# Token-major copies by DMA, rotary halves in banks of their own, joint weights inside a turn, and new orders on every engine

## The chip, the cores and the metric

The kernel runs on 1 core of a Trainium2 chip. A time is the device's microseconds for one execution. TensorE multiplies, VectorE, ScalarE and GpSimd work on elements, SyncE (SP) only issues DMAs.

## The reference

Two branches run on the same normed input of 4 x 512 tokens with 128 features and are added to it. The first is a small attention in which the 16 heads of one token attend to each other. The second, which takes nearly all the time, is a stack of six layers of windowed attention and a feed-forward part:

```
for i in range(6):
    t = shift_tokens(x)                    # features 64..127 come from the token before
    q, k, v = t @ Wqkv[i]                  # 16 heads of 64
    q, k = l2norm(q) * qs, l2norm(k) * ks
    q, k = rotary(q, scale), rotary(k, 1 / scale)     # rotate_half swaps the two 32-halves of a head
    out = softmax(mask(q @ k.T * 8)) @ v   # windows of 32 queries see 64 keys
    x = out @ Wo[i] + x
    t = shift_tokens(x)
    a, gate = layernorm(t, g, b) @ W1[i] + b1
    x = (a * gelu(gate)) @ W2[i] + b2 + x
y = x0 + attention_of_heads(norm(x0)) + x
```

Everything is float32.

## The kernel before, in words

The work is cut into 24 **units**, one batch row of 512 tokens in one layer. A unit has four **tiles** of 128 tokens. The program is unrolled: each engine runs `turn(k)` for v = -1 to 24, and in a turn it works on parts of three units. An `off` of 0 to 3 is a tile of this unit, 4 and 5 are the first tiles of the next, -1 and -2 the last tiles of the one before. In `turn` the order of each engine's work is written out by hand, and each engine works through its own queue in that order; semaphores tie them. Turns 1 to 16 each also carry one tile of the first attention (`latent`, `attention_qkv`, `attention_project`, `heads_to_features` and their partners on the other engines).

For one tile:

- `proj` (L382): four 128x512 products of the shifted tokens xsa with the query and key weights wqk, into banks 0 to 2 in rotation; a bank holds 8 heads of 64.
- ScalarE squares each bank into sq. VectorE `rotate` (L963, L968) multiplies the bank by the cosine table into rot (one instruction of 512) and its swapped halves by the sine table into ms (two of 256). ms has two buffers, by tile.
- VectorE sums the squares (`squared_norms`, L978) and takes reciprocal roots (`norms`, L987 and L852 to L858). GpSimd adds ms to rot (`join`, L1179) and scales by the norm (`scale`, L1189).
- TensorE transposes rot (`to_features`, L409), ScalarE copies it to qT and kT, and `local_scores` (L433, L439) writes the mask and 128 small products into banks 6 and 7, 64 records per half.
- VectorE subtracts the maximum (`shift_scores`, L1001, L1003), ScalarE takes exponents, VectorE sums them (`sum_probs`), GpSimd divides (`divide`, L1199), TensorE transposes (`probs_to_keys`, L455).
- `weigh_tokens` (L470) does not use v. It weighs the *tokens* of the two windows that a window of queries sees, so it needs copies of xsa with tokens on the partitions. The product of value weights and output weights per head, mh, is made once per layer (`build_m`, L622, copied by ScalarE in `copy_m`, L829). `attention_out` (L485) then applies mh to the weighed tokens yT, 16 products a unit.

The token-major copies are xd, 18 slots of 32 tokens apart, each 64 tokens long: `window_tokens` (L395) makes 18 transposes of 128 columns in six groups of three, and ScalarE copies each group (L693). With steps of 32 and length 64 every window finds its keys once on partitions 0 to 63 and once on 64 to 127.

The middle and the feed-forward part follow: `middle` (L1023) makes x1, `to_tokens` (L496), `stats` and `norm_tokens` on VectorE, `normed_to_features` (L506), `widen` (L522), `gated` (L1053), `narrow` (L534), `finish` (L1061).

Transposes, weighings, widenings and the like share banks 3 to 5 in a **ring**, `RING`, a list in the order in which TensorE takes them; `ring_take` waits until the bank's previous user has been read. `build_m` stands between turns, before the turn of a layer's second unit, and takes four places of its own, with bank 2 of the ring twice (`M_BANK = ((0, 2), (1, 2))`).

SP issues the input, then all loads of a layer one after another in `load_layer`: the rotary vectors, wqk (waits for the last projection of the layer before), the value and output weights, the feed-forward weights (wait for x_done of the layer before).

## Time and profile before

| | |
|---|---|
| median of 3 runs | 1825.93 us (1825.11 to 1830.78) |
| the profiled execution, its own time | 1836.49 us |
| its span | 1834.7 us, mean granted clock 0.976 |
| TensorE (PE) busy | 1724.7 us, 94% |
| VectorE (DVE) busy | 1550.4 us, 85% |
| GpSimd (POOL) busy | 1154.4 us, 63% |
| ScalarE (ACT) busy | 1091.1 us, 59% |
| DMA | 23.98 MB, mean 13 GB/s |

Busy time is the time in which an engine has at least one instruction under way. Matmuls overlap: what one costs is read from its start to the start of the next, not from its duration. A float32 matmul has two records in the trace, a transpose one. The profiled execution was 10.6 us slower than the median of the runs.

### The profile page before, as it was taken

The page shows a single profiled execution, that of the slowest core. Times are in us where ns is not written, and L with a number is a line of the kernel's source. Part 1 is how long each engine was busy: PE and PEld are TensorE (multiplying, and loading weights), DVE is VectorE, ACT ScalarE, POOL GpSimd, SP SyncE. Part 2 cuts the span into 40 slices and gives each one's busy share as a digit, 9 for nine tenths or more (in the row PEclk, how much of TensorE's full clock was granted, in tenths as well). Part 3 has the DMA queues.
Part 4 walks back from the last instruction along what each step waited for, and adds up shares of the span by engine and source line. Part 5 has one row for each costly group of instructions (what it writes and reads, how often), then busy time and mean ns, then how long its engine had stood idle before and what let it go on. Part 6 is the DMA issues. An engine that isn't in the chain of part 4 may idle for free.

```text
span 1834.7 us, 46707 instructions
## 1 busy us (share of the span) xinstructions
PE 1724.7 (94%) x19280; PEld 1015.4 (55%) x19280; DVE 1550.4 (85%) x3401; ACT 1091.1 (59%) x1936; POOL 1154.4 (63%) x543
## 2 busy tenths in 40 slices
PE   3899999999999999999999999999999999999986
PEld 1556555555555555556555555555555555555553
DVE  5989899989999888999897899998797797797752
ACT  1657557566576475665655657656566576576561
POOL 2776677666766766767666676685475575565540
PEclk8899999999999999999999999999999999999987
DMA  4000001000001000000100000100000010000001
GB/s 112 2 2 2 2 2 47 2 16 2 2 2 47 1 17 2 2 2 2 47 2 16 1 2 2 47 2 17 1 2 2 3 46 4 11 2 1 2 2 46
DMA packets 23059, 23.98 MB, mean 13 GB/s; under 512 B 2080, under 2 KB 20160, under 8 KB 22080
## 3 DMA queue, kind: packets, MB, share of 16 engines
q1 hardware_dynamic: 22848, 20.99, 4.0%
q8 instruction: 154, 2.52, 0.6%
q14 instruction: 57, 0.47, 0.1%
HBM read 19.93 MB, written 1.05 MB: 11 GB/s over the span
## 4 chain that ended last, share of the span: by engine, by line
PE 83%; DVE 11%; issue 3%; ACT 1%; DMA 1%; POOL 1%; POOLq 0%; DVEq 0%; SPq 0%; ACTq 0%
PE banks L485 18%; PE banks L382 17%; PE banks L470 12%; PE banks L409 7%; PE banks L522 7%; PE banks L439 7%; PE banks L455 4%; PE banks L534 4%; PE banks L395 2%; DVE oraw L941 2%; PE banks L433 1%; DVE ss L978 1%; DVE sm L1003 1%; DVE negm L1001 1%; DVE st L863 1%
## 5 line engine op out<-in xcount | busy, mean ns | idle before, releaser
L1189 POOL TENSOR_TENSOR rot<-rot,ny 128x1024 f32<-128x1024 f32 x192 | 365.3, 1903 | 298.5 <-DVE ny L858 288.2
L1179 POOL TENSOR_TENSOR rot<-rot,ms 128x1024 f32<-128x1024 f32 x192 | 453.8, 2363 | 65.2 <-DVE ms L968 65.2
L382 PE MATMUL banks<-wqk,xsa 128*128 128x512 f32 x768 | 409.3, 626 | 20.1 <-DMA wqk<-in_wqkv 13.3
L485 PE MATMUL banks<-yT,mh 128*128 128x512 f32 x768 | 351.0, 596 | 0.0
L963 DVE TENSOR_TENSOR rot<-banks,tab 128x512 f32<-128x512 f32 x384 | 260.0, 677 | 106.7 <-ACT sq L684 103.4
L729 ACT ACTIVATE yT<-banks 128x512 f32<-128x512 f32 x384 | 210.6, 594 | 182.1 <-PE banks L470 180.6
L1199 POOL TENSOR_TENSOR pn<-sm,rinv 128x1024 f32<-128x1024 f32 x96 | 182.7, 1903 | 210.7 <-DVE rinv L1015 210.7
L684 ACT ACTIVATE sq<-banks 128x512 f32<-128x512 f32 x384 | 229.3, 600 | 126.1 <-PE banks L382 126.1
L968 DVE TENSOR_TENSOR ms<-banks,tab 128x256 f32<-128x256 f32 x768 | 286.2, 414 | 0.0
L470 PE MATMUL banks<-pT,xd 64*128 64x256 f32 x1536 | 254.0, 411 | 4.6 <-issue 1.8
L409 PEld LDWEIGHTS banks<-consts,rot 128*128 128x128 f32 x1536 | 181.5, 142 | 111.9 <-issue 100.9
L470 PEld LDWEIGHTS banks<-pT,xd 64*128 64x128 f32 x1536 | 165.4, 191 | 117.9 <-issue 84.0
L978 DVE TENSOR_REDUCE ss<-sq 128x16 f32<-128x1024 f32 x192 | 228.9, 1202 | 1.9
L409 PE MATMUL banks<-consts,rot 128*128 128x128 f32 x1536 | 216.5, 276 | 4.0 <-POOL rot L1189 4.0
L485 PEld LDWEIGHTS banks<-yT,mh 128*128 128x128 f32 x768 | 139.5, 191 | 141.2 <-issue 141.2
L382 PEld LDWEIGHTS banks<-wqk,xsa 128*128 128x128 f32 x768 | 127.7, 194 | 120.1 <-issue 106.5
L439 PE MATMUL banks<-kT,qT 64*32 64x64 f32 x12288 | 161.9, 225 | 16.9 <-issue 16.9
L439 PEld LDWEIGHTS banks<-kT,qT 64*32 64x32 f32 x12288 | 133.0, 105 | 52.2 <-issue 52.2
L705 ACT ACTIVATE kT<-banks 128x512 f32<-128x512 f32 x192 | 111.5, 601 | 79.9 <-PE banks L409 79.8
L705 ACT ACTIVATE qT<-banks 128x512 f32<-128x512 f32 x192 | 114.7, 598 | 68.8 <-PE banks L409 68.8
L522 PE MATMUL banks<-xn,w_s 128*128 128x512 f32 (+1 forms) x288 | 140.2, 612 | 1.0 <-issue 1.0
L1013 DVE TENSOR_REDUCE prob_sum<-sm 128x16 f32<-128x1024 f32 x96 | 116.3, 1211 | 29.0 <-ACT sm L712 28.8
(105 smaller groups left out, 2100.6 us busy)
## 6 DMA issues: line engine op xcount, KB each, us to landing
wqk<-in_wqkv SPq DMA_DIRECT2D x6, 1024.0 KB, 5.1
wv_s<-in_wvt SPq DMA_DIRECT2D x6, 512.0 KB, 6.5
wo_s<-in_wo SPq DMA_DIRECT2D x6, 512.0 KB, 7.7
w_s<-in_w SPq DMA_DIRECT2D x6, 341.0 KB, 3.0
w_s<-in_w SPq DMA_DIRECT2D x6, 192.0 KB, 3.0
out<-rot SPq DMA_DIRECT2D x4, 256.0 KB, 2.5
qk_vec<-in_qks SPq DMA_DIRECT2D x6, 128.0 KB, 4.3
tab_base<-in_ftab SPq DMA_DIRECT2D x1, 512.0 KB, 3.4
```

The lines of the kernel that those rows point to most:

```text
L382: mm(ps[:, PROJ_BANK[i], :], xsa[:, c:c + P], wqk[:, n * 512:(n + 1) * 512], start=True, stop=True).then_inc(S["qk_full"], 1)
L409: last = tr(bank[:, j * P:(j + 1) * P], r[:, c * P:(c + 1) * P], ident)
L439: last = mm(ps[W * i:W * i + W, 6 + e, p * 2 * W:(p + 1) * 2 * W], qT[64 * e:64 * e + 64, t % 2, p, W * i:W * i + W], kT[64 * e:64 * e + 6 ...
L470: last = mm(bank[:, i * 256:(i + 1) * 256], xd[64 * e:64 * e + 64, t * WT + wi + 2 * (1 - e), :], pT[64 * e:64 * e + 64, :, W * wi:W * wi ...
L485: last = mm(ps[:, 7, :], mh[:, e, p, :], yT[:, e, p, :], start=(n == 0), stop=(n == 2 * PAIRS - 1))
L522: mm(bank[0:m, :], w1_s[:, c0:c0 + m], xnT, start=True, stop=True).then_inc(full, 1)
L684: fn(sq[:, heads, :].rearrange("p h e -> p (h e)"), ps[:, PROJ_BANK[off % TILES * 4 + n], :], ACT.Square).then_inc(S["sq_ready"], 1)
L963: nc.vector.tensor_tensor(rot[:, t % 2, heads, :], src, tab[:, 2 * s, t, :].unsqueeze(1).to_broadcast([P, 8, E]), ALU.mult)
L968: last = nc.vector.tensor_tensor(ms[:, t % 2, heads, o:o + E // 2], src[:, :, i:i + E // 2], tab[:, 2 * s + 1, t, o:o + E // 2].unsqueeze( ...
L978: nc.vector.tensor_reduce(ss[:, s * H:(s + 1) * H], sq[:, s * H:(s + 1) * H, :], AXX, ALU.add).then_inc(S["ss_ready"], 1)
L1179: g.tensor_tensor(rot[:, off % 2, heads, :], rot[:, off % 2, heads, :], ms[:, off % 2, heads, :], ALU.add).then_inc(S["join_done"], 1)
L1189: g.tensor_tensor(rot[:, off % 2, heads, :], rot[:, off % 2, heads, :], ny[:, off % 2, heads].unsqueeze(2).to_broadcast([P, H, E]), ALU.mu ...
```

## The change

- `xd` and `window_tokens` go. `token_major` makes four transposes of xsa per unit into one bank ("xt" in the ring), ScalarE copies it to x_tok, and SP moves it by ten DMAs (`move_tokens`) inside SBUF to x_win, which holds for each tile and window the 64 tokens on partitions 0 to 63 and again on 64 to 127. `weigh_tokens` waits for x_moved once a unit. xsa loses its padding.
- The columns of the query and key weights are reordered by the host so that a bank of `proj` holds one 32-half of 16 heads. `rotate` then issues two instructions of 16 x 32; one writes rot, the other the opposite half of ms. ms has one buffer; its writer waits for the join of the tile before. `squares` writes sq with a stride. The banks rotate by a plain modulo 3.
- `build_m` and `copy_m` become `build_joint` and `joint`, two groups half a turn apart in the turn of a layer's first unit, as members of the ring.
- SP's loads of a layer are spread over turns, as members of its own `turn`.
- rsin lies in prod instead of in a tile of its own.
- The orders of all engines are written anew.

The diff, cut to its core:

```diff
+MOVES = 10
 RING = (
     [("y", -2, i) for i in range(0, 4)] + [("t", 0, i) for i in range(0, 4)] + [("p", -1, i) for i in range(0, 2)]
...
+    + [("y", -1, i) for i in range(0, 4)] + [("xt", 0, 0)] + [("t", 1, i) for i in range(0, 2)]
+    + [("m", 0, i) for i in range(0, 2)] + [("t", 1, i) for i in range(2, 4)] + [("ln", -1, 0)]
...
-        xd = sbuf("xd", [P, XD_SLOTS, D])
+        x_tok = sbuf("x_tok", [P, TILES, D])
+        x_win = sbuf("x_win", [P, TILES, WT, D])
-        ms = sbuf("ms", [P, 2, 2 * H, E])
+        ms = sbuf("ms", [P, 2 * H, E])
...
+            def next_qk(k):
+                if k.unit(0) and k.unit(1) and k.unit(1)[1] == 0:
+                    load_qk(k.unit(1)[0])
...
+            def move_tokens(k, off):
+                if k.unit(off) is None:
+                    return
+                ring_emptied(sp, k, "y", off * TILES - 1, 2, 3)
+                ring_emptied(sp, k, "xt", off, 0)
+                for r in range(0, P, 2 * W):
+                    sp.dma_start(x_win[r:r + W, 1:TILES, 0, :], x_tok[P - W:P, 0:TILES - 1, :]).then_inc(S["x_moved"], 16)
+                    sp.dma_start(x_win[r + W:r + 2 * W, :, 0, :], x_tok[0:W, :, :]).then_inc(S["x_moved"], 16)
+                    for i in range(1, WT):
+                        sp.dma_start(x_win[r:r + 2 * W, :, i, :], x_tok[W * (i - 1):W * (i + 1), :, :]).then_inc(S["x_moved"], 16)
+            def turn(k):
+                next_rotary(k)
+                move_tokens(k, 0)
+                next_qk(k)
+                next_joint(k)
+                next_ffn(k)
...
+                    wait(pe, S["prod_ready"], g * 4 + n - 2)
+                    mm(ps[:, (g * 4 + n) % 3, :], xsa[:, c:c + P], wqk[:, n * 512:(n + 1) * 512], start=True, stop=True).then_inc(S["qk_full"], 1)
+            def token_major(k, off):
+                pe.wait_ge(S["xsa_ready"], k.v + off + 1)
+                bank, full = ring_take(k, ("xt", off, 0))
+                for t in range(TILES):
+                    last = tr(bank[:, t * P:(t + 1) * P], xsa[:, t * P:(t + 1) * P], ident)
...
+                if k0 == 0 and t == 0:
+                    pe.wait_ge(S["x_moved"], (k.v + off // TILES + 1) * (MOVES * 16))
```

TensorE's new order (in this and the next two the removed lines are left out):

```diff
             def turn(k):
                 weigh_tokens(k, -2, 0, 2)
+                proj(k, 1, 1, 2)
                 weigh_tokens(k, -2, 2, 4)
                 to_features(k, 0, 0, 1)
+                proj(k, 1, 2, 3)
                 latent(k)
                 proj(k, 1, 3, 4)
+                to_features(k, 0, 1, 4)
                 attention_qkv(k)
                 proj(k, 2, 0, 1)
                 probs_to_keys(k, -1, 0, 2)
                 local_scores(k, 0, 0)
+                weigh_tokens(k, -1, 0, 2)
                 local_scores(k, 0, 1)
                 proj(k, 2, 1, 2)
                 weigh_tokens(k, -1, 2, 4)
+                proj(k, 2, 2, 3)
+                token_major(k, 0)
+                attention_out(k, 0, 8)
+                proj(k, 2, 3, 4)
+                attention_out(k, 8, 12)
                 to_features(k, 1, 0, 1)
+                attention_out(k, 12, 13)
                 to_features(k, 1, 1, 2)
                 proj(k, 3, 0, 1)
                 attention_out(k, 13, 16)
+                build_joint(k, 0)
+                to_features(k, 1, 2, 3)
                 proj(k, 3, 1, 2)
+                to_features(k, 1, 3, 4)
+                proj(k, 3, 2, 3)
+                to_tokens(k)
+                probs_to_keys(k, 0, 0, 2)
                 local_scores(k, 1, 0)
                 local_scores(k, 1, 1)
+                weigh_tokens(k, 0, 0, 2)
                 to_features(k, 2, 0, 1)
                 proj(k, 3, 3, 4)
+                to_features(k, 2, 1, 4)
+                weigh_tokens(k, 0, 2, 4)
                 heads_to_features(k)
                 local_scores(k, 2, 0)
+                local_scores(k, 2, 1)
                 normed_to_features(k)
                 proj(k, 4, 0, 1)
+                build_joint(k, 1)
+                proj(k, 4, 1, 2)
                 probs_to_keys(k, 1, 0, 2)
...
                 local_scores(k, 3, 0)
                 local_scores(k, 3, 1)
```

rotate:

```diff
-                nc.vector.tensor_tensor(rot[:, t % 2, heads, :], src,
-                                        tab[:, 2 * s, t, :].unsqueeze(1).to_broadcast([P, 8, E]), ALU.mult)
...
+                src = ps[:, (g * 4 + n) % 3, :].rearrange("p (h e) -> p h e", e=E // 2)
+                nc.vector.tensor_tensor(rot[:, t % 2, heads, here:here + E // 2], src, table(0, here), ALU.mult)
+                wait(dve, S["join_done"], (g - 1) * 2 + s + 1)
+                nc.vector.tensor_tensor(ms[:, heads, there:there + E // 2], src, table(1, there), ALU.mult).then_inc(S["prod_ready"], 1)
```

The first half of VectorE's new order:

```diff
             def turn(k):
                 rotate(k, 1, 2)
                 attention_bias(k)
+                rotate(k, 1, 3)
                 attention_rotate(k)
+                squared_norms(k, 1, 0)
                 squared_norms(k, 1, 1)
+                shift_scores(k, 0)
                 rotate(k, 2, 0)
                 norms(k, 1)
                 attention_scores(k)
+                squared_norms(k, 2, 0)
                 rotate(k, 2, 1)
                 rotate(k, 2, 2)
+                rotate(k, 2, 3)
+                attention_sums(k)
                 sum_probs(k, 0)
                 squared_norms(k, 2, 1)
                 rotate(k, 3, 0)
                 middle(k)
                 norms(k, 2)
+                rotate(k, 3, 1)
                 squared_norms(k, 3, 0)
+                stats(k)
                 shift_scores(k, 1)
                 attention_weigh(k)
                 norm_tokens(k)
                 sum_probs(k, 1)
...
```

GpSimd's new order:

```diff
             def turn(k):
+                join(k, 1, 1)
                 attention_products(k)
                 scale(k, 1, 0)
+                scale(k, 1, 1)
                 join(k, 2, 0)
+                attention_values(k)
                 divide(k, 0)
                 scale(k, 2, 0)
                 join(k, 2, 1)
                 scale(k, 2, 1)
                 divide(k, 1)
                 join(k, 3, 0)
                 next_tables(k)
                 scale(k, 3, 0)
                 join(k, 3, 1)
+                join(k, 4, 0)
                 scale(k, 3, 1)
                 divide(k, 2)
                 scale(k, 4, 0)
+                join(k, 4, 1)
+                scale(k, 4, 1)
+                divide(k, 3)
+                join(k, 5, 0)
```

## Rows read from the trace of the kernel before

**Rows 1.** The page: span, engines' busy time, shares of the chain

```profile
span 1834.7 us, 46707 instructions
...
PE 1724.7 (94%) x19280; PEld 1015.4 (55%) x19280; DVE 1550.4 (85%) x3401; ACT 1091.1 (59%) x1936; POOL 1154.4 (63%) x543
...
PE 83%; DVE 11%; issue 3%; ACT 1%; DMA 1%; POOL 1%; POOLq 0%; DVEq 0%; SPq 0%; ACTq 0%
```

**Rows 2.** Windows: stretch, length, busy us (instructions) by engine, clock, DMA share, GB/s

```profile
263.69:335.20 71.51, 70.29 (x799) 41.26 (x798) 67.17 (x144) 45.22 (x81) 53.05 (x26) 1.00 0.11 31
1302.09:1370.06 67.97, 67.89 (x791) 40.17 (x789) 57.50 (x130) 44.14 (x77) 41.05 (x21) 1.00 0.01 2
```

**Rows 3.** Timeline of TensorE in one turn: start, us, line, what

```profile
704.44 0.49 PE L395 MATMUL banks<-consts,xsa 128*128 128x128 f32 x3
704.77 1.02 PE L485 MATMUL banks<-yT,mh 128*128 128x512 f32 x2
...
724.15 0.49 PE L395 MATMUL banks<-consts,xsa 128*128 128x128 f32 x3
724.57 0.86 PE L439 MATMUL banks<-kT,qT 64*32 64x64 f32 x64
725.36 0.55 PE L395 MATMUL banks<-consts,xsa 128*128 128x128 f32 x3
725.74 0.60 PE L409 MATMUL banks<-consts,rot 128*128 128x128 f32 x4
726.18 0.60 PE L455 MATMUL banks<-consts,pn 128*128 128x128 f32 x4
...
756.73 0.55 PE L395 MATMUL banks<-consts,xsa 128*128 128x128 f32 x3
757.20 0.81 PE L439 MATMUL banks<-kT,qT 64*32 64x64 f32 x58
...
770.88 1.48 PE L439 MATMUL banks<-kT,qT 64*32 64x64 f32 x128
772.29 1.14 PE L470 MATMUL banks<-pT,xd 64*128 64x256 f32 x8
```

**Rows 4.** SP's timeline at the start, and DMA issues: KB each, us to landing

```profile
4.18 0.43 SPq L294 DMA_DIRECT2D avs<-in_avec  x1
...
7.02 0.43 SPq L294 DMA_DIRECT2D wout_s<-in_wout  x1
...
wqk<-in_wqkv SPq DMA_DIRECT2D x6, 1024.0 KB, 5.1
...
wup_s<-in_wup SPq DMA_DIRECT2D x1, 32.0 KB, 2.9
...
xtok<-in_x SPq DMA_DIRECT2D x1, 0.5 KB, 6.4
```

**Rows 5.** Timeline of TensorE: a turn that holds a build of joint weights

```profile
335.20 7.03 PE L485 MATMUL banks<-yT,mh 128*128 128x512 f32 x16
...
390.88 1.16 PE L622 MATMUL banks<-wo_s,wv_s 64*128 64x128 f32 x16 [1.26 <-ACT mh L829]
...
411.02 7.03 PE L485 MATMUL banks<-yT,mh 128*128 128x512 f32 x16
```

**Rows 6.** Timeline of VectorE: one rotate and what follows it

```profile
710.52 0.69 DVE L963 TENSOR_TENSOR rot<-banks,tab 128x512 f32<-128x512 f32 x1
711.13 0.74 DVE L968 TENSOR_TENSOR ms<-banks,tab 128x256 f32<-128x256 f32 x2
711.79 1.21 DVE L978 TENSOR_REDUCE ss<-sq 128x16 f32<-128x1024 f32 x1
```

**Rows 7.** Timelines of VectorE and TensorE: x1, and the wait for on

```profile
720.77 0.69 DVE L1023 TENSOR_TENSOR x<-banks,xT 128x512 f32<-128x512 f32 x1
...
732.20 0.33 PE L357 MATMUL banks<-consts,on 128*128 128x128 f32 x1 [1.00 <-DVE on L942]
```

**Rows 8.** Timeline of TensorE: a stop without a releaser

```profile
884.68 0.33 PE L439 MATMUL banks<-kT,qT 64*32 64x64 f32 x11 [3.31 <-issue]
```

More of the change, by code:

```diff
@@ L487, in attention_out, with build_joint @@
                     last.then_inc(S["attn_full"], 1)
+            def build_joint(k, j):
+                if k.unit(0) is None or k.unit(0)[1]:
+                    return
+                if j == 0:
+                    pe.wait_ge(S["mw_loaded"], k.unit(0)[0] * 32 + 32)
+                taken = [ring_take(k, ("m", 0, 2 * j + e)) for e in range(2)]
+                for i in range(4):
+                    p = 4 * j + i
+                    for e, (bank, full) in enumerate(taken):
+                        last = mm(bank[:, i * D:(i + 1) * D], wv_s[64 * e:64 * e + 64, p, :], wo_s[64 * e:64 * e + 64, p, :],
+                                  start=True, stop=True)
+                        if i == 3:
+                            last.then_inc(full, 1)
             def to_tokens(k):
@@ L1113, in turn @@
                 shift_scores(k, 3)
-            run_turns(dve, turn, lambda k, l: None)
+                rotate(k, 5, 0)
+                sum_probs(k, 3)
+                rotate(k, 5, 1)
+            run_turns(turn)
             dve.wait_ge(S["x_done"], B + L * B)
```

376 lines of the change are left out of this document (145 added, 231 removed).

## The prediction

> **What bounds the kernel now.** Start with the page's engine lines and its chain [rows 1]: TensorE is busy 94% of a span of 1834.7 us and holds 83% of the chain that ended last; VectorE is busy 85% and holds 11%. So two engines are near the bound, and what must be read is one turn (one of 24 units of 512 tokens), not the whole. A turn can be measured from one long run of output matmuls (L485 x16) to the next. The windows [rows 2] show two kinds: a turn that also carries a tile of the first attention, 71.51 us with TensorE busy 70.29 and VectorE 67.17; and a later one without it, 67.97 us with TensorE 67.89 and VectorE 57.50. The reader is to see that TensorE never rests in either, that in the first kind VectorE has only 4.3 us to spare, and that ScalarE (45.2) and GpSimd (53.1) are far from it. The first attention has 16 tiles, so 16 turns are of the first kind and 8 of the second. Whatever is taken out of TensorE's queue shortens a turn one for one, down to VectorE's floor.
>
> **1. Token-major copies (the xd groups).** Before, each unit makes six groups of three 128x128 transposes (L395), each copied by ScalarE. What one costs is read from start to start in TensorE's timeline [rows 3], since durations overlap: 704.44 to 704.77 is 0.33 us among plain work (a second such group 0.32), 724.15 to 724.57 is 0.42, 725.36 to 725.74 is 0.38, and inside the scores of tile 3, 756.73 to 757.20, 0.47 (the sixth, 2.6 us on, likewise). Sum 0.33 + 0.32 + 0.42 + 0.38 + 0.47 + 0.47 = 2.39 us. After, one group of four transposes does it; four cost 725.74 to 726.18, 0.44 us. Net 1.95 us a unit, 24 times: **-46.8 us**. Bounds: 14 transposes fewer at 0.11 each, 1.54 us (-37), if every crossing returns elsewhere; all of 2.39 (-57) at most. ScalarE loses five copies; it has 26 us to spare, so they are worth nothing.
>
> **2. The ten moves.** SP now issues ten SBUF-to-SBUF DMAs per unit. For each half of the partitions they are 32 x 3, 32 x 4 and three times 64 x 4 rows of 512 B, 992 packets; both halves 1984, 1.02 MB. The trace has no such move, so it is bounded. Seven loads in a row were issued 0.47 us apart, 4.18 to 7.02, and landed some 3 us after their issue [rows 4], so they overlap: ten need 10 x 0.47 + 3 = 8 us. The input load, 2048 packets of 512 B, landed 6.4 us after issue. Together, taken one behind the other, some 8 to 14 us; I take 10. The cover: they are issued about 1 us into the output matmuls (ScalarE copies x_tok out right after the four transposes) and first wanted by weigh_tokens(k, 0, 0, 2). Between lie 16 output matmuls (13.8 us at 0.86 for a pair of records), three projections (2.6), transposes (1.8), to_tokens (0.4), probs_to_keys (0.9), scores of tile 1 (0.33 + 1.41): 21 us. So the moves are hidden: **0**. Without cover they would cost 10 us a turn. Queued behind them on SP are only weight loads. The next layer's wqk waits for the last projection of this one and lands in 5.1 us; until proj(4, 0) the new order leaves transposes (1.3), a weighing (1.1), scores (1.7) and transposes (0.4), 4.5 us: short by 0.4 to 1 in five layers, **+2**. In the turn of 71.51 us the DMA share was already 0.11 (weights of a layer), and TensorE lost nothing by it.
> The Trainium skill speaks against it: SBUF — State Buffer says that a transfer over 64 partitions reaches only eight of sixteen ports, measured 196 GB/s (Door 1: The DMA port swizzle), that two transfers on the two halves serialize ("Can I just issue two DMAs to hit both halves?"), and that each pays about 2 us fixed (The DMA setup-cost knee). By the bandwidth alone 1.02 MB needs 5.2 us; if the fixed part too came ten times one after another, an estimate from this page is 25 us, 4 too late a turn, and the sum would be about 96 us worse. No row has an SBUF-to-SBUF move to tell; the overlapping loads speak for the first.
>
> **3. Order of the scores.** A tile's scores in one piece take 1.41 us (770.88 to 772.29), in two pieces 0.79 each (724.57 to 725.36) [rows 3]. Before, tiles 1, 2 and 3 are cut in two; after, only tile 0 is, around a weighing. 2 x 0.17 = 0.34 us. Stretches that use 64 rows of the array fall from 13 to 9 a turn; three of the four crossings saved are already in step 1, the fourth is worth about 0.1 (0.42 against 0.33). 0.44 x 24: **-11 us** (0 to -24).
>
> **4. Joint weights.** Before, they are built between turns; the turn from 335.20 to 411.02 holds a build and takes 75.8, 4.3 more than its neighbour, of which TensorE waits 1.26 for its banks to be copied (the second group reuses bank 2) [rows 5]. The 32 matmul pairs stay. After, two groups lie half a turn apart, on banks of the common ring. I credit the wait and a little of the joining: 1.4 us, six times, **-8** (-4 to -12).
>
> **5. Rotary parts in banks of their own.** The weights' columns are laid so that one bank holds one half of each of 16 heads. rotate then issues two instructions of 512 instead of one of 512 and two of 256; start to start these take 0.61 (710.52 to 711.13) and, both halves, 0.66 (711.13 to 711.79) [rows 6]. A wide one twice, 1.22, against 1.27: 0.05 x 16, 0.8 us of VectorE a turn. Bounds: 0 (a strided write slower by as much) to 1.5 (were a wide one 0.59, at its best in the turn). ScalarE's squares now write with a stride; at 0.60 they have room. GpSimd's joins move no other data. ms has one buffer instead of two, so the second product of (tile, s) waits for the join of the tile before. Following the queues, each join comes at least 3 us ahead of that product; the tightest is rotate(4, 2) behind scale(3, 0) and join(3, 1), 4.3 us of GpSimd under 5.0 of VectorE. **0** (0 to +1 us a turn, if GpSimd is late: queued behind a waiting rotate are norms and scores, for which scale and TensorE wait).
>
> **6. The wait for `on`, and VectorE's floor.** In the first kind of turn TensorE waits 1.0 us at the transpose of `on` [rows 7]: from the end of the output matmuls (720.77, where x1 is made) to `on` (TensorE goes on at 732.20) VectorE does x1, norms, squared norms, rotate, scores, statistics and the sums of `oraw` without a gap, 11.4 us. The new order keeps these same operations between the same points and puts about as much TensorE work beside them (one weighing more, window groups fewer), so I keep this wait; the next late thing is proj(4, 1), which needs rotate(3, 2). TensorE's pace would be 71.5 - 1.95 - 0.44 = 69.1 us; VectorE's busy time falls to 67.2 - 0.8 = 66.4, 96% of that instead of 94%. For waits on this tighter engine I charge 0.3 us in 16 turns, **+5** (0 to +30).
>
> **7. Clock and instruction fetch.** After a stop the granted clock falls to 1.2 GHz for 3.4 us or more; before, a stop of 3.31 us with no releaser stands at 884.68 [rows 8], and the like elsewhere. Neither the program's length nor its starts and ends change much: **0** (-7 to +10).
>
> **Sum.** -46.8 + 2 - 11 - 8 + 5 = -59, with the 0 terms; I round to -60. The profiled execution took 1836.49 us (1834.7 of span and 1.8 around it), so its successor would be 1776. The median of the runs shown is 1825.93, 10.6 lower; the forecast there is **1766 us**, 3.3% faster.
>
> **Rivals.**
> A. The stalls go as well. The new orders may leave TensorE only its work and VectorE only its own: the first kind at 67.1 us (VectorE's 66.4 and unavoidable gaps), the second at 66: 16 x 4.4 + 8 x 2 + 8 = 94, **1731**. For it: TensorE is idle for 110 us of the span [rows 1]. Against: much of that is the fill and the end, which keep their chains, and `on` is set by VectorE's own 11.4 us. Chance 0.17.
> B. VectorE becomes the bound through late joins or new waits: 1.5 us of the 2.4 come back in 16 turns: -60 + 24 = -36, **1790**. For it: 4.3 us of spare time and one ms buffer. Against: the joins' distance. Chance 0.16.
> C. Instruction fetch suffers: the moves' 1984 packets a turn stand among fetches, and whole score tiles draw 256 records in 1.41 us. One stop of 1.1 us and a clock drop of 3.4 us at half speed (1.7) each turn, 2.8 x 24 = 67: **1833**, no gain. Against: the turn with a DMA share of 0.11. Chance 0.07.
> D. The other side: the moves run one behind another. At 3.0 us of landing and 0.47 of issue each, 35 us against a cover of 21: TensorE stands at weigh_tokens(k, 0, 0, 2) 14 us in each unit, 24 x 14 = +336, **2102**; it decides against the change from 21 + 60 / 24 = 23.5 us on. For it: nothing but that no such move is in the trace. The page named in step 2 has this rule, at a smaller price. Chance 0.06.
> The forecast itself keeps 0.54.
>
> **How the numbers follow.** The forecast's own range is 1750 to 1785. With A and B, 1722 to 1808 holds 0.83. A measurement of this kernel tells 0.3% (5.5 us) from no change. Faster: the forecast, A and B, 0.54 + 0.17 + 0.16 = 0.87; C lies on the edge, 0.04 of it within 0.3% and 0.03 slower; with D's 0.06, slower is 0.09.
>
> **What would show it.** In the profile after: transposes of xsa down from 18 to 4 a unit and no xd copies; turns of 69 and 65.5 us from one L485 x16 to the next; no wait of TensorE on the DMA into x_win, its landings under 10 us; rotate's pairs at 0.60 start to start; scores at 1.41 in three tiles of four; no 1.26 us before a joint group; about 1 us before `on` in 16 turns. It would be wrong if weigh_tokens waited for x_moved, if ms waited for GpSimd, or if the stops without a releaser grew beyond 25 us in all.

## The result, and the profile after

The changed kernel takes **1803.75 us** (1801.53 to 1804.95, 4 runs) against **1825.52 us** (1821.61 to 1830.78, 4 runs, the three shown earlier among them). The ratio is 0.9878, 95% interval 0.985 to 0.9905: faster by 1.2%, 22 us, where 60 us were forecast. Its profiled execution took 1803.07 us.

The page of the changed kernel:

```profile
span 1801.3 us, 45896 instructions
...
PE 1657.4 (92%) x18944; PEld 958.9 (53%) x18944; DVE 1576.4 (88%) x3017; ACT 1045.8 (58%) x1816; POOL 1155.2 (64%) x544
...
PE 62%; DVE 26%; issue 6%; ACT 3%; POOL 2%; DMA 1%; POOLq 0%; DVEq 0%; SPq 0%; ACTq 0%
```

Read it against [rows 1]. TensorE's busy time is 67 us less. VectorE has 384 instructions fewer and is busy 26 us *more*, and its share of the chain is 26% instead of 11%. That is where to look.

Windows of the changed kernel (length; busy us and instructions of TensorE, its weight loads, VectorE, ScalarE, GpSimd; clock, DMA share, GB/s): sixteen turns (fifteen with a tile of the first attention and the first without), the six after them, the end, then single turns.

```profile
195.40:1344.40 1149.00, 1092.46 (x12641) 630.21 (x12642) 1082.65 (x2016) 702.79 (x1227) 803.71 (x365) 1.00 0.10 26
1344.40:1751.23 406.83, 387.28 (x4506) 227.21 (x4505) 324.57 (x653) 245.02 (x420) 237.49 (x118) 0.98 0.08 21
1751.23:1801.30 50.07, 32.53 (x75) 15.42 (x74) 12.14 (x31) 6.57 (x9) 0.00 (x0) 0.74 0.15 42
...
195.40:267.15 71.75, 67.83 (x784) 38.77 (x784) 68.47 (x128) 43.63 (x77) 50.39 (x22) 1.00 0.07 16
267.15:339.69 72.54, 68.08 (x783) 39.11 (x784) 69.28 (x128) 43.63 (x77) 53.15 (x26) 1.00 0.11 32
...
339.69:412.95 73.26, 70.09 (x815) 40.84 (x815) 68.01 (x128) 45.42 (x81) 50.41 (x22) 1.00 0.15 38
...
557.86:630.41 72.55, 68.06 (x783) 39.05 (x783) 69.28 (x128) 43.63 (x77) 53.14 (x26) 1.00 0.11 32
...
847.51:920.09 72.58, 68.10 (x784) 39.11 (x784) 69.38 (x128) 43.48 (x77) 53.16 (x26) 1.00 0.12 32
...
1277.70:1344.40 66.70, 65.51 (x776) 37.75 (x775) 56.92 (x115) 42.04 (x73) 41.28 (x20) 1.00 0.07 17
```

The same three stretches of the kernel before, and single turns of its own: the first, the fourth and the fifth of these hold a build, the second and the third are partners of 557.86 and 847.51.

```profile
191.97:1370.06 1178.09, 1141.39 (x12868) 671.80 (x12866) 1054.07 (x2273) 731.54 (x1308) 802.99 (x366) 0.99 0.04 11
1370.06:1789.52 419.46, 404.63 (x4583) 239.84 (x4581) 324.44 (x729) 257.01 (x446) 236.70 (x118) 0.98 0.03 8
1789.52:1834.70 45.18, 29.03 (x71) 13.91 (x69) 12.13 (x31) 5.97 (x8) 0.00 (x0) 0.76 0.15 47
...
335.20:411.02 75.82, 72.59 (x832) 43.28 (x830) 66.48 (x143) 47.29 (x85) 50.34 (x22) 1.00 0.04 11
554.47:630.87 76.40, 73.98 (x800) 42.78 (x798) 67.28 (x144) 45.45 (x81) 53.03 (x26) 0.96 0.10 29
...
850.33:926.93 76.60, 72.06 (x800) 42.34 (x798) 66.60 (x143) 45.33 (x81) 53.06 (x26) 0.98 0.10 29
926.93:1006.48 79.55, 74.28 (x831) 44.49 (x830) 66.46 (x143) 47.28 (x85) 50.33 (x22) 0.98 0.04 10
...
1224.59:1302.09 77.50, 74.43 (x825) 44.02 (x824) 64.14 (x141) 47.89 (x85) 46.18 (x22) 0.96 0.04 10
```

Profile against profile, 1834.7 becomes 1801.3: 3.4 us more before the first of these turns (191.97 to 195.40), 29.1 less in sixteen turns, 12.6 less in six, 4.9 more at the end; -33.4 in all. The medians differ by only 22 us; the profiled execution before was 10.6 us slower than its median, so about a third of the 33.4 is that execution's own. In a turn without a tile of the first attention TensorE's busy time falls by 2.4 us, as forecast, and the turn by half of that, from 67.97 [rows 2] to 66.70, where 65.5 was forecast. A turn with one did not get shorter at all: TensorE has 2.2 to 2.5 us less to do, but 71.75 and 72.54 stand against 71.51. VectorE's busy time there is 69.28 with the tables' loads, where it was 67.17 and 66.4 was forecast. The build turn, 75.82, is 73.26.

So where do the 29.1 us of the sixteen turns come from? From six of them. The four turns with a build took 75.82, 75.08, 79.55 and 77.50 us and take 73.26, 71.94, 72.49 and 69.03: 21.2 less. Two turns without one, 76.40 and 76.60, are 72.55 and 72.58: 7.9 less. The other ten add up to the same as before. In four of the six (76.40, 76.60, 79.55, 77.50) TensorE's granted clock was 0.96 or 0.98 before and is 1.00 after. The turn of 71.51 us, which the prediction took for the first kind, was among the shortest: the sixteen averaged 73.6, and average 71.8 now.

TensorE's waits in the changed kernel (us in total, times, longest; L395 is `proj`, L418 `to_features`, L448 `local_scores`, L495 `attention_out`):

```profile
PE banks L495 <- DVE sm L1004: 21.4, 16, 1.3
PE banks L418 <- POOL rot L1192: 17.1, 20, 4.9
PE banks L395 <- DVE ms L972: 16.2, 14, 3.2
...
PE banks L448 <- issue: 9.3, 9, 1.6
...
PE banks L371 <- DVE on L946: 5.8, 11, 0.6
```

The wait for `on`, 1.0 us in each of 16 turns [rows 7], has shrunk to 5.8 us in all. In its place TensorE stands 1.3 us, 16 times, at the output matmuls, for a bank that VectorE must first read in `shift_scores(k, 0)`. In the turn from 195.40 to 267.15 its waits are 1.3 there, 1.0 for `ms` (a projection's bank that `rotate` has not read yet), 0.5 for `on` and 1.1 in three smaller ones: 3.9, which is the turn less TensorE's busy time. In the turn of 71.51 us before it waited 1.1 us, for `on` alone. VectorE is late. Why it is, its groups of instructions tell (busy us, mean ns of one; idle before). Changed kernel:

```profile
L913 DVE TENSOR_TENSOR prod<-qkv,attn_tables 128x128 f32<-128x128 f32 x32 | 42.5, 1365 | 0.0
...
L988 DVE TENSOR_SCALAR ss<-ss 128x32 f32<-128x32 f32 x96 | 31.3, 327 | 1.7
...
L926 DVE TENSOR_TENSOR att<-att,am 128x256 f32<-128x256 f32 x16 | 20.8, 1299 | 0.5
...
L873 DVE TENSOR_SCALAR lss<-mv 128x4 f32<-128x4 f32 x24 | 12.0, 499 | 0.8
```

Kernel before, the same four:

```profile
L987 DVE TENSOR_SCALAR ss<-ss 128x32 f32<-128x32 f32 x96 | 32.7, 340 | 0.8
...
L909 DVE TENSOR_TENSOR rsin<-qkv,attn_tables 128x128 f32<-128x128 f32 x32 | 7.7, 278 | 0.0
...
L922 DVE TENSOR_TENSOR att<-att,am 128x256 f32<-128x256 f32 x16 | 6.8, 424 | 0.5
...
L869 DVE TENSOR_SCALAR lss<-mv 128x4 f32<-128x4 f32 x24 | 4.5, 186 | 0.8
```

The sine products of the attention tile take 1365 ns instead of 278, with the same shape, number and operands; the subtraction of its scores' maximum 1299 instead of 424; a step on four variances 499 instead of 186. Together with the norms' first step, which is a little shorter, that is 34.8 + 14.0 + 7.5 - 1.4 = 55 us more, some 3 us a turn. The page shows 26 because `rotate` gives 25 back (its products by the sine table took 286.2 us in halves and take 261.2 whole). Now put the timelines of the two engines beside each other. VectorE in the changed kernel:

```profile
259.00 0.42 DVE L910 TENSOR_TENSOR rqk<-qkv,attn_tables 128x256 f32<-128x256 f32 x1
259.33 2.66 DVE L913 TENSOR_TENSOR prod<-qkv,attn_tables 128x128 f32<-128x128 f32 x2
262.02 0.43 DVE L915 TENSOR_TENSOR rqk<-rqk,prod 128x256 f32<-128x256 f32 x1
```

GpSimd in the same stretch:

```profile
259.16 2.47 POOL L1182 TENSOR_TENSOR rot<-rot,ms 128x1024 f32<-128x1024 f32 x1 [0.47 <-DVE ms L972]
262.53 4.50 POOL L1151 TENSOR_TENSOR prod<-rqk 128x2048 f32<-128x2048 f32 x1 [0.90 <-DVE rqk L915]
```

GpSimd's join runs from 259.16 to 261.63; VectorE's two products, each with both inputs in SBUF, begin at 259.33 and are over only at 261.99. The subtraction at 201.01 (1.31 us) likewise ends just behind GpSimd's two scales, 198.28 to 202.04. So the theory: **a VectorE instruction with two inputs in SBUF, and some small steps on one tile in SBUF, stand until the instruction under way on GpSimd is over; the new orders lay three of them under GpSimd's instructions.** The Trainium skill has a rule for the first of these, in SBUF — State Buffer, section Who interferes with whom: a VectorE instruction with two SBUF inputs contends with a GpSimd instruction that reads SBUF, and the lock is exclusive, so that the later one is blocked until the other is over. By that rule, the traces agree (1365 against 278 ns, 1299 against 424). That steps with one input stand too is taken from the traces: the step on the variances and, below, the norms' first step, both `tensor_scalar`. Not every instruction with one SBUF input does: the sum of the squares, a reduction over 1024 elements, takes 1202 ns before and 1203 after.

Call this theory P. Its rivals: the products are slow since they share a tile (`prod`) with other work (k3), or the moves slow them (k1, k2 and k18 tell); and, as to the time, theory Q: VectorE's standing only fills time in which it would have waited anyway, while the order and the waits between engines hold the turns at 71.7 (k7, k10 and k15 tell).

### The profile page after: what moved, and what is told of

Same layout as the page of the kernel before. It is cut to its first block, busy times and chain, and to the rows that moved or that the text cites. A ratio compares the mean times of both kernels' runs of the same rounds, so it can differ in the third digit from the quotient of the medians.

```text
span 1801.3 us, 45896 instructions
## 1 busy us (share of the span) xinstructions
PE 1657.4 (92%) x18944; PEld 958.9 (53%) x18944; DVE 1576.4 (88%) x3017; ACT 1045.8 (58%) x1816; POOL 1155.2 (64%) x544
## 4 chain that ended last, share of the span: by engine, by line
PE 62%; DVE 26%; issue 6%; ACT 3%; POOL 2%; DMA 1%; POOLq 0%; DVEq 0%; SPq 0%; ACTq 0%
PE banks L495 19%; PE banks L395 12%; PE banks L418 7%; PE banks L480 7%; PE banks L547 5%; PE banks L448 4%; DVE ss L979 4%; PE banks L464 3%; DVE negm L1002 3%; PE banks L559 2%; DVE prod L913 2%; DVE ms L972 2%; DVE rot L970 2%; DVE oraw L945 2%; DVE sm L1004 2%
## 5 line engine op out<-in xcount | busy, mean ns | idle before, releaser
L395 PE MATMUL banks<-wqk,xsa 128*128 128x512 f32 x768 | 409.8, 619 | 29.9 <-DVE ms L972 16.2
L495 PE MATMUL banks<-yT,mh 128*128 128x512 f32 x768 | 348.8, 598 | 21.4 <-DVE sm L1004 21.4
L734 ACT ACTIVATE yT<-banks 128x512 f32<-128x512 f32 x384 | 215.2, 595 | 199.0 <-PE banks L480 197.7
L972 DVE TENSOR_TENSOR ms<-banks,tab 128x512 f32<-128x512 f32 x384 | 261.2, 680 | 1.2 <-POOL rot L1182 1.2
L418 PEld LDWEIGHTS banks<-consts,rot 128*128 128x128 f32 x1536 | 177.2, 142 | 129.5 <-issue 91.6
L495 PEld LDWEIGHTS banks<-yT,mh 128*128 128x128 f32 x768 | 143.0, 191 | 188.4 <-issue 163.2
L480 PE MATMUL banks<-pT,x_win 64*128 64x256 f32 x1536 | 235.8, 407 | 5.7 <-issue 4.7
L418 PE MATMUL banks<-consts,rot 128*128 128x128 f32 x1536 | 220.9, 279 | 18.0 <-POOL rot L1192 17.1
L979 DVE TENSOR_REDUCE ss<-sq 128x16 f32<-128x1024 f32 x192 | 229.0, 1203 | 0.3
L480 PEld LDWEIGHTS banks<-pT,x_win 64*128 64x128 f32 x1536 | 150.5, 188 | 95.9 <-issue 69.2
L395 PEld LDWEIGHTS banks<-wqk,xsa 128*128 128x128 f32 x768 | 122.3, 193 | 101.9 <-issue 63.8
L448 PE MATMUL banks<-kT,qT 64*32 64x64 f32 x12288 | 149.7, 225 | 9.3 <-issue 9.3
L448 PEld LDWEIGHTS banks<-kT,qT 64*32 64x32 f32 x12288 | 129.0, 105 | 41.7 <-issue 41.7
L547 PE MATMUL banks<-xn,w_s 128*128 128x512 f32 (+1 forms) x288 | 135.0, 620 | 1.0 <-issue 1.0
L1002 DVE TENSOR_REDUCE negm<-banks 128x16 f32<-128x1024 f32 x96 | 117.1, 1220 | 20.1 <-PE banks L448 18.6
L725 ACT ACTIVATE pT<-banks 128x512 f32<-128x512 f32 x192 | 108.7, 604 | 40.9 <-PE banks L464 40.2
```

The source lines that it names most:

```text
L395: mm(ps[:, (g * 4 + n) % 3, :], xsa[:, c:c + P], wqk[:, n * 512:(n + 1) * 512], start=True, stop=True).then_inc(S["qk_full"], 1)
L418: last = tr(bank[:, j * P:(j + 1) * P], r[:, c * P:(c + 1) * P], ident)
L448: last = mm(ps[W * i:W * i + W, 6 + e, p * 2 * W:(p + 1) * 2 * W], qT[64 * e:64 * e + 64, t % 2, p, W * i:W * i + W], kT[64 * e:64 * e + 6 ...
L480: last = mm(bank[:, i * 256:(i + 1) * 256], x_win[rows, t, w, :], pT[rows, :, W * w:W * w + W], start=True, stop=True)
L495: last = mm(ps[:, 7, :], mh[:, e, p, :], yT[:, e, p, :], start=(n == 0), stop=(n == 2 * PAIRS - 1))
L547: mm(bank[0:m, :], w1_s[:, c0:c0 + m], xnT, start=True, stop=True).then_inc(full, 1)
```

## The experiments

Each ran on one chip with runs of the kernel before, whose median was 1830.9 us for k1, k2, k3 and k7, 1828.44 for k10, k11, k13 and k14, 1834.14 for k15, k17 and k18, and 1830.42 for k16. Kernels are compared across groups by their ratios to it; 0.001 is 1.8 us. A difference of two ratios is known to some 0.003 to 0.005, 6 to 9 us. A sharper measure is the first regular turn of each profile, one with a tile, without tables, without a build and at a clock of 1.00, from one first output matmul to the next: 71.75 us in the changed kernel. Orders in the diffs are those of an engine's `turn`.

**k1: attention_rotate three instructions later.**

```
 rotate(k, 1, 3)
-attention_rotate(k)
 squared_norms(k, 1, 0)
 squared_norms(k, 1, 1)
+attention_rotate(k)
```

> VectorE's attention_rotate moved behind the two squared_norms that follow it, nothing else. Theory P (a VectorE instruction with both inputs in SBUF stands still while GpSimd's join(1, 1) runs): the sine products fall from 1365 to about 280 ns, VectorE gains 2.2 us in each of 16 turns, a turn goes from 71.75 to about 69.5 us, the time from 1804 to about 1769. Rival R (they are slow because they now write into prod): they stay at 1365 ns, time 1804. Rival T (TensorE or something else sets the turn): they fall, but the time stays at 1804.

1783.39 us, ratio 0.9741 (0.9707 to 0.9776): a reorder of one item on VectorE gains 1.4%, and the regular turn is 70.69 us. The time expected was 1769. The sine products are back at 278 ns (7.7 us in all), but the norms' first step has taken the place. The norms in the changed kernel are above (327 ns); in k1:

```profile
L988 DVE TENSOR_SCALAR ss<-ss 128x32 f32<-128x32 f32 x96 | 55.5, 578 | 1.7
```

One of them starts at 264.31 and takes 1.13 us for 32 elements; GpSimd's products of the attention tile run from 260.88 to 265.40. So theory P held for the products and missed what would come next; of the 35 us expected, 20 came.

**k2: on GpSimd, the attention tile's products ahead of join(1, 1).**

```
-join(k, 1, 1)
 attention_products(k)
+join(k, 1, 1)
```

> On GpSimd alone, attention_products(k) ahead of join(k, 1, 1), so that no GpSimd work runs during attention_rotate; VectorE's order is untouched. Theory P: the sine products fall to about 280 ns and the time to about 1769, as with the other edit. Rival R: they stay at 1365 ns, 1804. If the late join matters instead, ms waits for GpSimd and the time is over 1804.

1781.29 us, ratio 0.9734 (0.9696 to 0.9771). VectorE's own order is that of the changed kernel, and the sine products fall to 284 ns all the same: it is what GpSimd does beside them that made them long. The norms' step is at 577 ns here too, the regular turn 70.62 us, and the time again above the 1769 expected.

**k3: the sine products in a tile of their own.**

```
-rsin = prod[:, 0:2 * P]
+rsin = sbuf("rsin", [P, 2 * P])
```

> rsin gets a tile of its own again, nothing else. Theory P: nothing changes, 1365 ns and 1804 us. Rival R: the sine products fall to about 280 ns and the time to about 1769.

1803.01 us, ratio 0.9852 (0.9813 to 0.9891), no different from the changed kernel, and the products stay as they were:

```profile
L913 DVE TENSOR_TENSOR rsin<-qkv,attn_tables 128x128 f32<-128x128 f32 x32 | 42.4, 1365 | 0.0
```

The rival of the shared tile has fallen.

**k7: fourteen transposes more per unit**, in `token_major`, read by nobody; the same number that the change takes away.

```
-for t in range(TILES):
+for t in [i % TILES for i in range(18)]:
     last = tr(bank[:, t * P:(t + 1) * P], xsa[:, t * P:(t + 1) * P], ident)
```

> token_major makes 18 transposes instead of 4 into the same bank (the first 14 are overwritten), 1.54 us more of TensorE per unit, the number that the kernel before made. If VectorE sets the 16 turns with a tile of the first attention, they are hidden there and cost 1.54 us in the 8 others: 1804 + 12 = 1816. If TensorE sets all turns: 1804 + 37 = 1841 or more.

1807.38 us, ratio 0.9868 (0.9825 to 0.991). TensorE is busy 1689.6 us instead of 1657.4, and the time rises by 3.6 us against the changed kernel's 1803.75, by 4.4 against k3, which has the changed kernel's time and ran on the same chip; both lie within the noise, and below the 12 expected. The regular turn is 71.77, against 71.75. So in the changed kernel TensorE does not set these turns: some 90% of what step 1 of the prediction took from it buys nothing there. The seven turns from the first without a tile on grow by 3.7 us where 1.54 each was expected (473.53 to 477.23); what sets those is not shown.

**k10: one collision cleared more widely.** k2, and on VectorE:

```
+rotate(k, 2, 1)
 norms(k, 1)
 attention_scores(k)
 squared_norms(k, 2, 0)
-rotate(k, 2, 1)
+attention_subtract(k)
```

`attention_subtract` is the last instruction of `attention_scores`, the subtraction, which leaves that function.

> Three collisions taken away at once: attention_products ahead of join(1, 1) on GpSimd, as before; on VectorE rotate(2, 1) ahead of norms(1), so that the first step of norms(1) no longer starts under join(1, 1); and the subtraction of the attention's maximum behind squared_norms(2, 0), so that it does not start under the scales of tile 1. Theory P: 0.9 us (subtraction) and 1.0 us (first step of norms) come off VectorE's turn on top of the 2.2 of the sine products, and a turn goes from 70.6 to about 69.2 us, where TensorE sets it; the time to about 1760. Rival Q (the first move gave all there was, what is left is TensorE and the wait for on): 1781, as with the first move alone.

1783.03 us, ratio 0.9759 (0.973 to 0.9789): nothing gained over k1 and k2 in the time, though the regular turn fell to 70.13; 1760 was expected. The norms' step fell to 220 ns, but the subtraction met the next join. VectorE in k10:

```profile
203.47 2.48 DVE L931 TENSOR_TENSOR att<-att,am 128x256 f32<-128x256 f32 x1
```

GpSimd in k10:

```profile
203.32 2.35 POOL L1188 TENSOR_TENSOR rot<-rot,ms 128x1024 f32<-128x1024 f32 x1
```

Over all 16 it is 39.6 us, 2477 ns each. The collision was moved, not removed: VectorE's busy time fell by 15 and 17 us against k2 and k1, where 1.9 in each of 16 turns, 30, were expected. This kernel could not tell "VectorE sets the turn" from "something else does".

**k11: k10 with the step on the variances moved** from behind the statistics (`stats`) into `norm_tokens`, where GpSimd is at rest.

```
-token_stats(step, lambda i: xn[:, i, :], TILES, st6, mv, lss[:, :])
+token_stats(step, lambda i: xn[:, i, :], TILES, st6, mv, None)
...
+step.done(v.tensor_scalar(lss[:, :], mv[:, 0:TILES, 1], EPS, None, ALU.add))
 rsqrt(step, lny[:, :], lss[:, :], TILES)
```

> The kernel with three collisions taken away, and the last step of the layer norm's statistics (a tensor_scalar that took 500 ns instead of 190) moved into norm_tokens, where GpSimd has no work. It lies on VectorE's way to on: 0.3 to 0.4 us a turn if VectorE still sets that stretch, 5 to 8 us in all; 0 if TensorE does.

1779.31 us, ratio 0.9735 (0.9714 to 0.9755), 0.0024 below k10: 4 us, inside the two intervals. The step itself falls from 541 to 162 ns, 24 times, 9 us of VectorE. The regular turn is 69.98 us, 0.15 less.

**k13: k10 with the fourteen transposes of k7.**

> The kernel with three collisions taken away, plus the 14 transposes that the earlier run had added (they are overwritten). With VectorE freed TensorE should set the turns: 24 x 1.54 = 37 us more than without them. In the changed kernel itself the same 14 cost only 4 us. If they are still cheap (under 12 us), the token-major copies were not worth what the forecast gave them.

1809.33 us, ratio 0.9892 (0.9865 to 0.9919): 0.0133 above k10, 24 us, where the same addition cost 3 to 4 us in the changed kernel. The regular turn is 71.04, 0.91 more than in k10, where the changed kernel's grew by 0.02. With 26 us less of busy time, VectorE has let TensorE become the bound for the most part: the gain of step 1 was there, under VectorE's standing.

**k14: k10 with the old columns and the three-instruction rotate**, that is, without the rotary part of the change.

```
-nc.vector.tensor_tensor(ms[:, heads, there:there + E // 2], src, table(1, there), ALU.mult)
+for half in range(2):
+    o, i = half * E // 2, (1 - half) * E // 2
+    last = nc.vector.tensor_tensor(ms[:, heads, o:o + E // 2], src[:, :, i:i + E // 2],
...
```

> The kernel with three collisions taken away, but the projection's columns in the old order and rotate in three instructions again (one of 512, two of 256), squares without a stride; ms keeps one buffer. By start to start the three take 0.05 us more, 0.8 us of VectorE a turn: 0 to 13 us more where VectorE sets 16 turns. If a strided write costs something, it is faster.

1794.03 us, ratio 0.9818 (0.9797 to 0.984): 0.0059 above k10, 11 us. VectorE is busy 1570.2 us instead of 1550.8: 19.4 / 24 = 0.81 us a turn, of which a good half reaches the time. The regular turn is 70.55, 0.42 more than in k10.

**k15: the three collisions cleared at once.** k2, the step on the variances as in k11, and on VectorE:

```
-norms(k, 1)
 attention_scores(k)
-squared_norms(k, 2, 0)
+norms(k, 1)
 rotate(k, 2, 1)
+squared_norms(k, 2, 0)
```

> All three places are cleared at once: GpSimd multiplies the attention tile's products ahead of its join, VectorE's score subtraction falls between two of GpSimd's instructions, norms(1) falls where the join is over, and the step on the variances goes to where the norms are applied. Theory P (VectorE stands under GpSimd's instructions): sine products about 280 ns, the subtraction about 430, the norms' steps about 200, VectorE's busy time near 1520 us, the turn with an attention tile near 69 us and the time 1755 to 1765 us. Theory Q (the turn is set by the order and by waits between engines, and the standing only fills time that would be idle): the durations fall but the time stays at 1775 to 1783, as that of the two kernels cleared in part.

1773.14 us, ratio 0.9664 (0.9639 to 0.9689). Its groups:

```profile
L989 DVE TENSOR_SCALAR ss<-ss 128x32 f32<-128x32 f32 x96 | 28.2, 294 | 1.7
...
L914 DVE TENSOR_TENSOR prod<-qkv,attn_tables 128x128 f32<-128x128 f32 x32 | 7.8, 285 | 0.0
...
L927 DVE TENSOR_TENSOR att<-att,am 128x256 f32<-128x256 f32 x16 | 6.8, 425 | 0.5
...
L1039 DVE TENSOR_SCALAR lss<-mv 128x4 f32<-128x4 f32 x24 | 3.9, 162 | 0.0
```

And its windows: the same sixteen turns, six turns and end, then single turns.

```profile
191.75:1312.95 1121.20, 1089.15 (x12643) 629.50 (x12642) 1030.15 (x2015) 698.35 (x1227) 802.78 (x366) 1.00 0.10 26
1312.95:1720.49 407.54, 387.23 (x4507) 227.16 (x4505) 322.76 (x653) 244.94 (x420) 237.56 (x118) 0.98 0.08 21
1720.49:1770.70 50.21, 32.52 (x75) 15.38 (x74) 12.14 (x31) 6.57 (x9) 0.00 (x0) 0.74 0.15 42
...
191.75:261.23 69.48, 67.57 (x786) 38.75 (x784) 64.75 (x128) 43.30 (x77) 50.26 (x23) 1.00 0.07 16
261.23:331.51 70.28, 67.79 (x786) 39.02 (x784) 65.56 (x128) 43.30 (x77) 52.97 (x27) 1.00 0.12 33
```

VectorE lost 52.5 us of busy time in the sixteen turns (1082.65 to 1030.15), and the turns lost 27.8 (1149.00 to 1121.20); the later six are as they were (406.83 and 407.54). TensorE no longer waits at the output matmuls for VectorE. The norms' first step was expected at 200 ns and is at 294: the collision of norms(1) is gone (0.17 us at 195.24), but a later one stands, 0.62 us at 208.89, under GpSimd's division from 207.57 on. The absolute time, 1773, lies above the 1755 to 1765 expected, beside a kernel before that stood 8.6 us higher than in the first comparison; the ratio applied to 1825.5 gives 1764. Theory Q expected no gain over the partly cleared kernels; against k11 it is 0.0071, 13 us, with intervals that do not meet (6 us by the times themselves, 8 by the regular turns: 69.98 and 69.48, sixteen times). k15 is the fastest of all: 3.4% under the kernel before. It is 1.7% under the changed one by their times (1803.75 and 1773.14, 31 us; their spans differ as much) and 2.2% by the ratios (0.9664 / 0.9878 = 0.978, 39 us), with the changed kernel's work and nothing but places moved. Its order of VectorE is a new one, so what the order did by itself is not told apart here; k2, with VectorE's order untouched, has 22 of these us by the times, against k3.

**k16: k15 with the fourteen transposes.**

> The cleared kernel (k15) with 14 more transposes of the window inputs in every tile, each 0.11 us of TensorE and needed by nobody. With the same addition the changed kernel lost 3.6 us and the kernel cleared in part (k10) 26. If TensorE sets every turn once VectorE stands under nothing, 14 x 0.11 x 24 = 37 us are added (ratio to the kernel before 0.985 to 0.989). If VectorE still sets the turns with an attention tile, they take it up and 4 to 15 us are added (0.968 to 0.975).

1797.35 us, ratio 0.982 (0.9786 to 0.9855): 0.0156 above k15, 29 us (24 by the times), between the two expectations. The intervals do not tell 29 from k13's 24; the regular turns do better. The 14 transposes, 1.54 us by the forecast's price, lengthen it by 0.02 us in the changed kernel, 0.91 in k10 and 1.39 in k15 (69.48 to 70.87). The price of the same work on TensorE grows as VectorE is freed, nearly to the full one.

**k17: the kernel before with one transpose in place of three in each of the six groups.** Its weighing uses incomplete copies of the tokens, so part of the mixing of tokens is left out.

```
-for j in range(XD_USE):
+for j in range(1):
     c = (XD_USE * i + j) * W
...
```

> The kernel before with one token-major transpose in each group of three: 12 of 18 TensorE transposes a tile are gone, the copies out of PSUM shrink to a third, and two of three windows are weighed with zeros in place of tokens, so that part of the mixing is left out. It isolates the part of the change that takes transposes away, without any new order. If TensorE sets every turn of the kernel before, as the prediction took it, 12 x 0.11 us x 24 tiles = 32 us are saved, time 1795 to 1800. If VectorE's floor lies close under the turns with an attention tile, those 16 give less and the saving is 15 to 22 us, time 1806 to 1813.

1813.53 us, ratio 0.9893 (0.986 to 0.9927): 0.0107, 20 us (13 to 26) of the 32 that twelve transposes a unit occupy. TensorE's wait for `on` grows from 17.8 to 25.4 us. Already in the kernel before, TensorE waits longer for VectorE before the whole is cashed.

**k18: the collision put into the kernel before.**

```
 # VectorE
-attention_rotate(k)
 squared_norms(k, 1, 1)
 rotate(k, 1, 3)
+attention_rotate(k)
 # GpSimd
-attention_products(k)
 join(k, 1, 1)
+attention_products(k)
```

> The kernel before with the collision put in: VectorE's attention_rotate behind rotate(1, 3), and GpSimd's join(1, 1) ahead of the attention tile's products. If a VectorE instruction with two inputs in SBUF stands until GpSimd's instruction ends, the sine products go from 278 ns to 1000 to 1400 ns each, up to 35 us of VectorE's time; and since TensorE still sets more of the turns here than in the changed kernel, the time rises by 10 to 35 us, to 1836 to 1860. If the long sine products come from something else in the changed kernel (moves, banks, queues), they stay below 350 ns and the time within 5 us of before.

1853.51 us, ratio 1.0097 (1.0065 to 1.0128): 18 us slower. The group, and one place in VectorE's timeline:

```profile
L909 DVE TENSOR_TENSOR rsin<-qkv,attn_tables 128x128 f32<-128x128 f32 x32 | 42.3, 1361 | 0.0
```

```profile
260.84 2.65 DVE L909 TENSOR_TENSOR rsin<-qkv,attn_tables 128x128 f32<-128x128 f32 x2
```

And on GpSimd:

```profile
260.67 2.46 POOL L1179 TENSOR_TENSOR rot<-rot,ms 128x1024 f32<-128x1024 f32 x1 [2.21 <-DVE ms L968]
```

There are no moves, no new banks and no new columns here, and the product is as long as in the changed kernel, to 4 ns. The order of two queues is enough. This group has 34.6 us more, and the norms' first step, at 478 instead of 340 ns, another 13.2; together they cost 18 us of time (12 to 23).

## Why the prediction was wrong, step by step

The direction held, and so did the work taken from TensorE. The step that failed is step 6, VectorE's floor: it was put at 66.4 us of work a turn with 5 us for waits in the whole, and VectorE was busy 68.5 to 69.3 us and held the turns. The rule it rests on, that what leaves TensorE's queue shortens a turn one for one down to that floor, failed with it. Two other terms were too small: step 4, and step 7, which put the stops and the clock at 0.

- **Step 1, token-major copies.** TensorE's busy time falls by 2.4 us in a turn of the second kind (67.89 to 65.51), with step 3's part in it: the size was right. That it comes off the time one for one was not. k17 got 20 of 32 us in the kernel before, k7 3 to 4 of 37 in the changed one, k16 24 to 29 of 37 with the collisions cleared.
- **Step 2, the moves.** Hidden, as forecast. SP in the changed kernel, and the landings (KB each, median us):

```profile
197.49 0.63 SPq L312 DMA_DIRECT2D x_win<-x_tok  x1
...
202.20 2.00 SPq L315 DMA_DIRECT2D x_win<-x_tok  x3
```

```profile
x_win<-x_tok SPq DMA_DIRECT2D x144, 128.0 KB, 2.5
...
x_win<-x_tok SPq DMA_DIRECT2D x48, 64.0 KB, 2.0
x_win<-x_tok SPq DMA_DIRECT2D x48, 48.0 KB, 2.0
```

  Ten issues from 197.49 to 204.20, the last landed 2.5 us after it was issued: 8.5 to 9.2 us in all, as one counts from that issue's start or its end, against 10 forecast and 21 of cover. TensorE never waits for x_win, and at the layers' changes it waits for wqk once, 0.18 us, where 2 us were charged. Rival D, each move behind the whole of the one before, is refuted: each lands 2.0 to 2.5 us after its issue (medians) although they are issued 0.66 to 0.68 us apart. The prediction's estimate of 25 us, from the Trainium skill's SBUF — State Buffer, took the fixed part of The DMA setup-cost knee ten times in a row; that is what the trace does not bear out. Single landings of 2.0 to 2.5 us agree with the fixed part of about 2 us stated there. The bandwidth stated for 64 partitions, 196 GB/s (Door 1: The DMA port swizzle), is not tested: 1.02 MB in 9.2 us are 111.
- **Step 3, whole scores.** A whole tile's draw is 1.47 us long (1.48 in one piece before [rows 3]). Its 11 us were not tested alone.
- **Step 4, joint weights.** 8 us forecast. The two build turns with a clock of 1.00 before and after lost 2.6 and 3.1 us (75.82 to 73.26, 75.08 to 71.94) where regular turns lost nothing; six times, 15 to 19 us, more than forecast. No run has the joint weights alone.
- **Step 5, rotary halves.** Start to start 0.60 and 0.60 (203.37, 203.97, 204.57), as forecast, and 0.81 us of VectorE a turn, as forecast (k14). Booked at 0 in time, it is worth 11 us in k10: where VectorE is the bound, its savings count. ms waits for GpSimd 1.2 us in the whole run.
- **Step 6, VectorE's floor.** The prediction carried VectorE's durations over from the trace before and subtracted 0.8. But the same sine products took 278 ns in the order before, 1365 in the new one, 284 once GpSimd's order was turned (k2), and 1361 in the kernel before with the new neighbours (k18): the duration hung on what GpSimd did beside them, and both orders were rewritten. Instead of 66.4 us VectorE is busy 69.28 in the turn with table loads. The regular turn was forecast at 69.1, measured at 71.75, and is 69.48 with the three places cleared: 2.65 us too long, sixteen times, 42 us, of which the clearing gives back 2.27 each. In the whole time it gives back 31 us by the times and 39 by the ratios (0.9878 - 0.9664 = 0.0214), so the charge of 5 us for a tighter VectorE should have been some 36 to 44. The wait for `on`, which was kept at 1.0 us, went to 0.4 on average, and the output matmuls took it over.
- **Step 7.** TensorE's stops without a releaser at the scores fell from 16.9 to 9.3 us, so rival C has nothing to stand on (the chain's share of such time rose from 3% to 6%; what it is made of is open). The clock of the sixteen turns is 1.00 instead of 0.99. The four turns with a lower clock before lost 23.4 us; with 2.9 taken off each of the two that hold a build, for step 4, 17.7 are left. This step's 0 was too small in the profiled executions, though part of it is the 10.6 us by which the one before was slow.
- **Rival B** came nearest in its number (1790, 14 us off) and in its headline, VectorE becomes the bound, but not in its mechanism: neither late joins nor the single ms buffer did it (`rotate` waits for GpSimd 1.2 us in the whole run). **A** did not come about, in k15 either: its regular turn is 69.48 us with TensorE busy 67.57, and the 1.9 between them are TensorE's waits, 1.0 for `ms`, 0.4 for `oT`, 0.3 for `kT` and 0.2 for `rot`.

With the collisions cleared the ratio is 0.9664, the forecast's was 1766 / 1825.93 = 0.9672. That agreement is partly luck: step 1 gives less than its 47, steps 4, 5 and 7 more than theirs.

Open: why the start is 3.4 and the end 4.9 us longer in the changed kernel (the end also in k15, whose first output matmuls, at 122.26, are 4 us later than the 118.25 before); how much of the clock's gain comes back in another execution; what k15 owes to VectorE's new order rather than to the cleared places; and why the norms' step stands although its input is a single tile: the runs show that it does, not why.

## What to carry to other kernels

When a change rewrites the orders of VectorE and GpSimd, don't carry durations over: list VectorE's instructions with two SBUF inputs, lay the two queues side by side, and ask what GpSimd has under way at each. Read every turn before one stands for all: the prediction's 71.5 us was among the shortest, and the gain that was measured came from the six longest. When an engine with 4 us to spare in 71 gets less relief than its neighbour, it is the next bound, and what was booked as free on it (0.8 us a turn) is worth time. A kernel whose busy time rises with fewer instructions is telling where the loss is: compare mean durations by group before anything else.

## What the runs showed of the hardware

- A VectorE instruction of 4 elements a partition took 499 ns on average and one of 32 elements 1.13 us in one place (k1), where 162 ns and 0.17 us are their own (k15); the long ones end where GpSimd's instruction ends. Such a short instruction can cost as much as a reduction over 1024 elements (1203 ns).
- Instructions that read a PSUM bank and a table in SBUF did not suffer: rotate's of 512 elements took 676 to 680 ns on average in every kernel. Neither did the reduction of the squares, with its one input in SBUF: 1202 or 1203 ns before, after, in k1 and in k15.
- Clearing one collision made another: k1, k2 and k10 each brought the stalled instruction back to its own time and lengthened a later one, 327 to 578 ns (norms) and 1299 to 2477 ns (subtraction).
- Moves inside SBUF of 48 to 128 KB, ten in a row from one queue, are issued 0.66 to 0.68 us apart, where the loads at the start were 0.47 apart [rows 4], and overlap: each lands 2.0 to 2.5 us after its issue.
